# Cross attention: one of each pair's two turned contexts is made on chip by fp32 transposes instead of loaded

**Trace summary.** The page is one execution under the profiler, slowest core; times in us unless marked ns, Lnnn a source line. Parts: engine busy times, 40 slices in busy tenths (PEclk is TensorE's granted clock), DMA queues, the critical chain, the costliest instruction groups (busy, mean ns, idle before and its releaser), DMA issues.

```text
span 1188.9 us, 21062 instructions
## 1 busy us (share of the span) xinstructions
PE 1148.2 (97%) x8033; PEld 1014.5 (85%) x8033; DVE 638.4 (54%) x1197; ACT 406.6 (34%) x795; POOL 360.9 (30%) x404
## 2 busy tenths in 40 slices
PE   4899999999999999999999999999999999999996
PEld 2576785899999999999999998889998989999895
DVE  1666566565566566556556556684443535445242
ACT  1555554333333333333333333451221313122130
POOL 1334371231321222132132223262332514234151
PEclk8899999999999999999999999999999999999998
DMA  9999921101001010100001002540010101001000
GB/s 356 369 421 417 385 71 37 40 2 58 2 22 35 0 57 0 40 17 22 35 0 57 0 36 69 164 160 17 20 36 1 37 0 35 18 18 37 1 19 18
DMA packets 37522, 93.02 MB, mean 78 GB/s; under 512 B 7587, under 2 KB 12086, under 8 KB 32982
## 3 DMA queue, kind: packets, MB, share of 16 engines
q1 hardware_dynamic: 37462, 92.22, 20.9%
HBM read 74.91 MB, written 17.30 MB: 78 GB/s over the span
## 4 chain that ended last, share of the span: by engine, by line
PE 92%; DVE 2%; SPq 1%; issue 1%; DMA 1%; POOL 1%; ACT 0%; DVEq 0%; POOLq 0%; ACTq 0%
PE b_z L43 6%; PE b_z L45 6%; PE b_z L44 6%; PE b_prob L43 5%; PE b_prob L45 5%; PE b_score L43 5%; PE b_prob L44 5%; PE b_score L45 5%; PE b_score L44 5%; PE b_read L43 3%; PE b_free L43 3%; PE b_read L45 3%; PE b_free L45 3%; PE b_read L44 3%; PE b_free L44 3%; PE b_z L1119 2%
## 5 line engine op out<-in xcount | busy, mean ns | idle before, releaser
L796 POOL TENSOR_TENSOR m_rot<-m_rot,m_rot_b 128x512 f32<-128x512 f32 x32 | 41.4, 1292 | 414.1 <-DVE m_rot_b L952 414.1
L1450 POOL TENSOR_TENSOR f_hT_lo<-f_h,f_hT_hi 128x512 fp32r<-128x512 f32 x64 | 89.5, 1399 | 92.2 <-ACT f_hT_hi L1493 87.2
L45 PE MATMUL b_z<-m_zT_hi,m_wq_hi 128*128 128x256 f32 x384 | 108.8, 283 | 0.0
L43 PE MATMUL b_z<-m_zT_lo,m_wq_hi 128*128 128x256 f32 x384 | 108.7, 283 | 0.0
L44 PE MATMUL b_z<-m_zT_hi,m_wq_lo 128*128 128x256 f32 x384 | 108.7, 283 | 0.0
L1549 DVE TENSOR_TENSOR f_h<-f_h 128x512 f32<-128x512 f32 x64 | 72.7, 1136 | 61.7 <-ACT f_h L1488 61.7
L922 DVE TENSOR_TENSOR m_oT_lo<-b_z,m_oT_hi 128x512 fp32r<-128x512 f32 x64 | 41.2, 686 | 68.1 <-ACT m_oT_hi L881 67.2
L958 DVE SCALAR_TENSOR_TENSOR m_qT_lo<-b_z,m_q_bias,m_qT_hi 128x256 fp32r<-128x256 f32 x128 | 56.0, 479 | 38.5 <-ACT m_qT_hi L857 37.9
L1493 ACT CAST f_hT_hi<-f_h 128x512 fp32r<-128x512 f32 x64 | 39.7, 621 | 103.4 <-DVE f_h L1549 103.4
L45 PEld LDWEIGHTS b_z<-m_zT_hi,m_wq_hi 128*128 128x128 f32 x384 | 72.8, 190 | 0.0
L44 PEld LDWEIGHTS b_z<-m_zT_hi,m_wq_lo 128*128 128x128 f32 x384 | 72.8, 190 | 0.0
(11 more groups left out here) (243 smaller groups left out, 3643.1 us busy)
## 6 DMA issues: line engine op xcount, KB each, us to landing
x_ctx_in<-ctx_rows_dram SPq DMA_DIRECT2D x16, 1024.0 KB, 9.6
x_ctxT<-ctx_turned_dram SPq DMA_DIRECT2D x15, 1024.0 KB, 9.8
z_scratch<-x_zbuf SPq DMA_DIRECT2D x16, 288.0 KB, 8.7
m_raw<-attn_raw_dram SPq DMA_DIRECT2D x6, 768.0 KB, 11.0
m_z_in<-z_scratch SPq DMA_DIRECT2D x8, 576.0 KB, 3.7
x_x_all<-x_dram SPq DMA_DIRECT2D x16, 256.0 KB, 9.8
x_scratch<-x_x_all SPq DMA_DIRECT2D x16, 256.0 KB, 9.2
m_x<-x_scratch SPq DMA_DIRECT2D x8, 512.0 KB, 3.6
```

What stands on the lines that cost most here:

```text
L43: nc.tensor.matmul(out, lh, rl, start=first, stop=False)
L45: return nc.tensor.matmul(out, lh, rh, start=False, stop=last)
L796: q.tensor_tensor(rot[:], rot[:], rot_b[:], ALU.add).then_inc(s["rot_ready"], 1)
L1450: g.tensor_tensor(hT_lo[:, 2 * n:2 * n + 2].rearrange("p m n -> p (m n)"), h[:, n % 2], hT_hi[:, 2 * n:2 * n + 2].bitcast(F32).rearrange(" ...
```

**Timings so far.**

| what | value |
| --- | --- |
| time, median of 3 runs | 1192.51 us (1191.86 to 1192.58) |
| span of the profiled execution | 1188.9 us (no separate time of that execution is given) |
| PE busy / PEld busy | 1148.2 us (97%) / 1014.5 us (85%) |
| DVE / ACT / POOL busy | 638.4 us (54%) / 406.6 us (34%) / 360.9 us (30%) |
| mean granted TensorE clock | 0.988 of full speed |
| DMA | 93.02 MB, 78 GB/s over the span; 335 GB/s over the first 180 us |
| the chain that ended last | PE 92%, DVE 2%, SyncE's queue 1%, DMA 1% |

**Task.**

```python
scores = jnp.einsum('bsd,bmd->bsm', hidden_states, memory_tokens) * scale
scores = jnp.where(memory_mask[:, None, :], scores, neg_inf)
attn = jax.nn.softmax(scores, axis=-1)
readout = jnp.einsum('bsm,bmd->bsd', attn, memory_tokens)
...
x = x + _L0_xattn_ref(_layernorm(x, axis=-1), ctx_2048, mask_BxS2_bk0)
x = x + _L0_attn_ref(_layernorm(x, axis=-1), ...)
x = x + _L0_ffn_ref(_layernorm(x, axis=-1), ...)
```

**Modification.** Of each pair, only the first sequence's turned context is still loaded (`ctxT_in`, 0.5 MB per pair, ring of four). The second's is made from the rows that are loaded for the readout: eight fp32 transposes of 128x128 per pair into `b_free`, in two sets of four, the first copied to `ctxT_made` by ScalarE, the second by VectorE, before the scores of that pair. The ring of rows grows from four to five and its loads are issued one pair earlier; the loads ahead of the first slot are put in another order. `turn_vectors` and its copy move from slot 13 to slot 15.

```diff
--- before.py
+++ after.py
@@ -185,9 +185,10 @@
 
     sb, pair = mem.rest, mem.rest.pair
     x_all = nc.alloc_sbuf_tensor_at("x_x_all", [P, PAIRS, HID], F32, offset=mem.x_tiles)
-    RING = 4
-    ctxT = mem.contexts("ctxT", [P, RING, KH, 2 * CTX])
-    ctx_in = mem.contexts("ctx_in", [P, RING, KH, HID])
+    RING, ROWS = 4, 5
+    ctxT_in = mem.contexts("ctxT_in", [P, RING, KH, CTX])
+    ctxT_made = mem.contexts("ctxT_made", [P, 2, KH, CTX])
+    ctx_in = mem.contexts("ctx_in", [P, ROWS, KH, HID])
     ident = mem.ident
     w_hi = sb("w_hi", [P, KH, ZW], F32R)
     w_raw = nc.alloc_sbuf_tensor_at("x_w_raw", [P, KH, ZW], F32, offset=sb.at)
@@ -222,11 +223,13 @@
     q_rstd = sb("q_rstd", [P, 2])
 
     b_turn0, b_turn1, b_score, b_prob, b_read = banks.turn0, banks.turn1, banks.score, banks.prob, banks.read
+    b_ctx = banks.free
     b_z = [banks.z0, banks.z1]
 
     s = {n: ctx.enter_context(nc.semaphore("x_" + n)) for n in (
-        "x_loaded0 x_loaded1 masks_loaded small_loaded w_loaded ctxT_first0 ctxT_first1 "
-        "ctxT_loaded0 ctxT_loaded1 ctxT_loaded2 ctxT_loaded3 ctx_loaded0 ctx_loaded1 ctx_loaded2 ctx_loaded3 x1_stored0 x1_stored1 "
+        "x_loaded0 x_loaded1 masks_loaded small_loaded w_loaded ctx_first "
+        "ctxT_loaded0 ctxT_loaded1 ctxT_loaded2 ctxT_loaded3 ctx_loaded0 ctx_loaded1 ctx_loaded2 ctx_loaded3 ctx_loaded4 "
+        "x1_stored0 x1_stored1 ctx_turned0 ctx_turned1 ctxT_made0 ctxT_made1 "
         "z_stored0 z_stored1 pool_setup consts masks_built w_hi w_lo "
         "stats0 var0 eps0 rstd0 shift0 norm0 turned0 xT0 stats1 var1 eps1 rstd1 shift1 norm1 turned1 xT1_hi xT1_lo "
         "scored maxed exped inverted validated p_turned pT "
@@ -258,12 +261,21 @@
         def load_ctxT(p):
             if p >= RING:
                 sp.wait_ge(s["scored"], p - RING + 1)
-            sp.dma_start(ctxT[:, p % RING], A["ctx_turned"][p]).then_inc(s[f"ctxT_loaded{p % RING}"], 16)
+            sp.dma_start(ctxT_in[:, p % RING], A["ctx_turned"][p]).then_inc(s[f"ctxT_loaded{p % RING}"], 16)
 
         def load_ctx(p):
-            if p >= RING:
-                sp.wait_ge(s["read"], p - RING + 1)
-            sp.dma_start(ctx_in[:, p % RING], A["ctx_rows"][p]).then_inc(s[f"ctx_loaded{p % RING}"], 16)
+            if p >= ROWS:
+                sp.wait_ge(s["read"], p - ROWS + 1)
+            sp.dma_start(ctx_in[:, p % ROWS], A["ctx_rows"][p]).then_inc(s[f"ctx_loaded{p % ROWS}"], 16)
+
+        def load_first_ctx():
+            half = KH // 2
+            sp.dma_start(ctx_in[:, 0, half:], A["ctx_rows"][0, :, half:]).then_inc(s["ctx_first"], 16)
+            load_ctxT(0)
+
+        def load_rest_of_first_ctx():
+            half = KH // 2
+            sp.dma_start(ctx_in[:, 0, 0:half], A["ctx_rows"][0, :, 0:half]).then_inc(s["ctx_loaded0"], 16)
 
         def load_small():
             for half in range(2):
@@ -292,8 +304,8 @@
                 load_x(p + 3, 1 - par)
             if has(p + 4):
                 load_ctxT(p + 4)
-            if has(p + 3):
-                load_ctx(p + 3)
+            if has(p + 4):
+                load_ctx(p + 4)
             if p == 3:
                 w.load_keys(sp)
             if 4 <= p < 4 + w.QUERY_LOADS:
@@ -310,20 +322,20 @@
                 store_z(p - 3, 1 - par)
 
         load_x(0, 0)
-        for h in range(2):
-            sp.dma_start(ctxT[:, 0, 2 * h:2 * h + 2], A["ctx_turned"][0, :, 2 * h:2 * h + 2]).then_inc(s[f"ctxT_first{h}"], 16)
+        load_first_ctx()
         sp.dma_start(mask_u8[:], A["mask_BxS2_bk0"]).then_inc(s["masks_loaded"], 16)
         sp.wait_ge(s["pool_setup"], 2)
         sp.dma_start(picks[0:BATCH, 0:PAIRS].rearrange("p a n -> p (a n)"), A["picks"]).then_inc(s["masks_loaded"], 16)
         load_x(1, 1)
-        load_ctx(0)
+        load_ctx(1)
         load_ctxT(1)
+        load_rest_of_first_ctx()
         load_x(2, 0)
-        load_ctx(1)
+        load_ctx(2)
         load_ctxT(2)
         sp.dma_start(w_raw[:], A["w_latent"].rearrange("(k p) n -> p k n", p=P)).then_inc(s["w_loaded"], 16)
-        load_ctx(2)
         load_small()
+        load_ctx(3)
         load_ctxT(3)
         slots(slot)
         return dict(store_z=store_z, store_x1=store_x1)
@@ -401,6 +413,11 @@
             act.wait_ge(s["z_made"], 2 * p)
             a.copy(xnT1_hi[:].rearrange(flat), b_turn1[:]).then_inc(s["xT1_hi"], 1)
 
+        def turned_ctx(p):
+            act.wait_ge(s["ctx_turned0"], p + 1)
+            act.wait_ge(s["scored"], max(p - 1, 0))
+            a.copy(ctxT_made[:, p % 2, :, 0:P], b_ctx[:].rearrange("p (k n) -> p k n", k=KH)).then_inc(s["ctxT_made0"], 1)
+
         def exp(p):
             act.wait_ge(s["maxed"], p + 1)
             act.wait_ge(s["p_turned"], p)
@@ -434,6 +451,8 @@
             if has(p - 2):
                 turned1_hi(p - 2)
             exp(p)
+            if has(p + 1):
+                turned_ctx(p + 1)
             if has(p - 3):
                 scale_q(p - 3, 1 - par)
             if has(p + 1):
@@ -446,6 +465,7 @@
 
         norm(0, 0, xn0, x_all[:, 0])
         turned0(0)
+        turned_ctx(0)
         slots(slot)
         return dict(turned_probs=turned_probs, turned1_hi=turned1_hi, squares=squares, scale_q=scale_q,
                     norm1=lambda p: norm(1, p, xn1, x_all[:, p]))
@@ -492,6 +512,11 @@
             dve.wait_ge(s["xT1_hi"], p + 1)
             dve.wait_ge(s["z_made"], 2 * p)
             split(xnT1_lo[:].rearrange(flat), b_turn1[:], xnT1_hi[:].rearrange(flat), s["xT1_lo"])
+
+        def turned_ctx(p):
+            dve.wait_ge(s["ctx_turned1"], p + 1)
+            dve.wait_ge(s["scored"], max(p - 1, 0))
+            v.tensor_copy(ctxT_made[:, p % 2, :, P:2 * P], b_ctx[:].rearrange("p (k n) -> p k n", k=KH)).then_inc(s["ctxT_made1"], 1)
 
         def maximum(p):
             dve.wait_ge(s["scored"], p + 1)
@@ -538,9 +563,11 @@
             validate(p)
             if has(p - 3):
                 latent_kv(p - 3, 1 - par)
+            if has(p + 1):
+                turned_ctx(p + 1)
             if has(p - 2):
                 bias(p - 2, par)
-            if p == PAIRS - 3:
+            if p == PAIRS - 1:
                 w.columns(dve)
             if p == 1:
                 dve.wait_ge(s["w_hi"], 1)
@@ -585,52 +613,64 @@
                              k == 0, k == KH - 1)
                 mm.then_inc(s["z_made"], 1)
 
+        def turn_ctx(p, c):
+            if c == 0:
+                pe.wait_ge(s["ctx_first"] if p == 0 else s[f"ctx_loaded{p % ROWS}"], 16 * (p // ROWS + 1))
+                pe.wait_ge(s["ctxT_made1"], p)
+            else:
+                pe.wait_ge(s["ctxT_made0"], p + 1)
+            turn(b_ctx, ctx_in[:, p % ROWS, CTX // P + c]).then_inc(s[f"ctx_turned{c}"], 1)
+
         def score(p):
             pe.wait_ge(s["xT0"], p + 1)
             pe.wait_ge(s["exped"], p)
-            if p:
-                pe.wait_ge(s[f"ctxT_loaded{p % RING}"], 16 * (p // RING + (1 if p % RING else 0)))
+            pe.wait_ge(s[f"ctxT_loaded{p % RING}"], 16 * (p // RING + 1))
+            pe.wait_ge(s["ctxT_made0"], p + 1)
+            pe.wait_ge(s["ctxT_made1"], p + 1)
             for k in range(KH):
-                if p == 0 and k % 2 == 0:
-                    pe.wait_ge(s[f"ctxT_first{k // 2}"], 16)
-                for b in range(2):
+                for b, of in enumerate((ctxT_in[:, p % RING, k], ctxT_made[:, p % 2, k])):
                     rows = slice(SEQ * b, SEQ * b + SEQ)
-                    t.matmul(b_score[rows, 0:CTX], xnT0[:, k, rows], ctxT[:, p % RING, k, CTX * b:CTX * b + CTX],
-                             start=k == 0, stop=False)
+                    t.matmul(b_score[rows, 0:CTX], xnT0[:, k, rows], of, start=k == 0, stop=False)
             if p == 0:
                 pe.wait_ge(s["masks_built"], 1)
             t.matmul(b_score[:, 0:CTX], picks[:, p].bitcast(BF16), mask_rows, start=False, stop=True).then_inc(s["scored"], 1)
 
         def read(p):
             pe.wait_ge(s["pT"], p + 1)
-            pe.wait_ge(s[f"ctx_loaded{p % RING}"], 16 * (p // RING + 1))
+            pe.wait_ge(s[f"ctx_loaded{p % ROWS}"], 16 * (p // ROWS + 1))
             pe.wait_ge(s["x1_done"], p)
             chunks = CTX // P
             for c in range(chunks):
                 for b in range(2):
                     rows = slice(SEQ * b, SEQ * b + SEQ)
-                    mm = t.matmul(b_read[rows], pT[:, c, rows], ctx_in[:, p % RING, chunks * b + c],
+                    mm = t.matmul(b_read[rows], pT[:, c, rows], ctx_in[:, p % ROWS, chunks * b + c],
                                   start=c == 0, stop=c == chunks - 1)
             mm.then_inc(s["read"], 1)
 
         def slot(p, par):
             score(p)
+            if has(p + 1):
+                turn_ctx(p + 1, 0)
             if has(p - 2):
                 turn1(p - 2)
             if has(p - 1):
                 read(p - 1)
             if has(p + 1):
                 turn0(p + 1)
+                turn_ctx(p + 1, 1)
```

(7 more changed lines are left out.)

**Effect.** Slower: a run takes 1.0% more time than it did.

The changed kernel takes 1204.06 us (median of 4 runs, 1203.61 to 1205.53) against 1192.55 us before (4 runs, 1191.86 to 1193.22): slower by 11.5 us, ratio 1.0100, 95% interval 1.0086 to 1.0114. The profiled execution has a span of 1202.0 us and took 1203.79 us.

A forecast was written before the change was run, and what follows sets the result against it. The prediction took TensorE to bound slots 3 to 15 of cross attention. To 1192.5 us it added 11.4 (transposes), 0.5 (copy wait) and 0.6 (head, net): 1205.0 us, range 1200.5 to 1209.5.

The forecast's parts named there:

- TensorE bounds the slots, not the queues: Cross attention, slots 3 to 15: gapless TensorE sets the 8.40 us slot; freed bandwidth buys nothing there.
- The strongest counter-case: Full queues pace the slots: gain of 0.4 us in 12 slots, 2 us at the head, 1186 us; faster 0.04.
- The price of a transpose set: Slots 3 to 14: each set holds TensorE 0.53 or 0.42 us, two sets about 0.95 us per slot, 11.4 us.
- The hand-over to the copies: Cross attention: ScalarE's copy has to end before the second set of transposes; 0.5 us over the stage.
- The head of the stage, the gain: Ahead of slot 3: 1 MB less queued before the fourth x tile, 2.4 us at 417 GB/s.
- The head of the stage, the loss: New transposes and copies ahead of the first scores and between VectorE's steps of slots 1 and 2: some 3 us.
- The end: End of the cross-attention stage: nothing changes, no time added.

**Why the prediction was right.**

The main cause of the slowdown, shown by adding it alone to the kernel before: the cross attention takes its 16 pairs of sequences one to a slot, TensorE works without a gap from slot 3 to slot 15, and eight fp32 transposes per pair were put into that work. With the transposes alone, all loads kept and nothing copied, the slot went from 8.40 to 9.247 us, exactly that of the changed kernel, and the time from 1193.86 to 1203.33 us (1203.03 us for the changed kernel in the same series). Twelve slots times 0.847 us are 10.2 us of the measured 11.5 us (1192.55 to 1204.06 us; forecast 1205.0 us, range 1200.5 to 1209.5).

- **TensorE bounds the slots, not the queues.** This was read from a timeline in which matmul groups follow each other with no idle entry, against a DMA share of 1.02. It held. With only one sequence's turned context loaded, used for both sequences' scores, and no transposes the slot stayed at 8.40 us while the queues went from 417 to 339 GB/s. The strongest counter-case, a slot paced by full queues and a time of 1186 us, is refuted by that run.
- **The price of a transpose set.** The forecast took the distance between the starts of neighbouring groups, 0.42 and 0.53 us for four transposes, 0.95 us for two sets; the slot grew by 0.847 us. The listed duration of a set, 0.60 us, would have given 1.2 us per slot and 14.4 us in all. The term was too large by 1.2 us over the stage, because the 0.53 us came from a set ahead of the readout matmuls and a new set follows at 0.44 us. With one transpose of four left in each set the slot was 8.60 us: 0.108 us for each transpose taken out. The Trainium skill, "TensorE: Matmul & The Clock Gate", Part 4, puts a transpose of 128x128 in bf16 at about 275 ns in a kernel, as a duration; the fp32 rows here list 0.60 us for four and are spaced 0.44 us, so a duration is not what a further one costs here.
- **The hand-over to the copies.** The forecast set 0.5 us over the stage for the wait of the second set on ScalarE's copy of the first. In slots 3 to 14 it was nothing: the slot is the same with the copies and without them, and no PE row there waits. Ahead of slot 3 it was 0.9 us, once (the point on the loss). The Trainium skill, "TensorE: Matmul & The Clock Gate", Part 4, says of a transpose that its output goes to PSUM, so that a copy has to follow; the trace has those copies, 0.58 us on ScalarE and 0.69 us on VectorE per pair, and in slots 3 to 14 both fit into idle time.
- **The head of the stage, the gain.** The forecast had 2.4 us won by an earlier fourth x tile (the load of the fourth pair's activations, on which slot 3 hangs), 3 us lost to the new transposes and copies ahead of slot 3, and +0.6 us net. This step failed in both terms and in the sign of the net: slot 3 started 0.51 us earlier. The gain was 1.4 us, as VectorE took the tile up at 28.38 us (row below) instead of 29.76 us. The forecast had turned 1 MB less ahead of the load into time by the queue's rate. By the sizes of the issues, 10.1 MB stood in the queue up to and with this tile before, and 9.1 MB after. Until the tile was taken up the queues had moved 29.76 x 357 = 10.6 MB before and 28.38 x 355 = 10.1 MB after: 0.5 MB less and not 1 MB, so more of what was issued behind the tile had gone ahead of it. The Trainium skill, "DMA: Bandwidth & Descriptors", section "Two DMAs through the same engine are not ordered", says that nothing orders DMAs across the 16 engines; the trace agrees, as counted here.

```profile
28.38 0.69 DVE L484 BATCH_NORM_STATS2 x_stats<-x_x_all 128x6 f32<-128x512 f32 x1 [9.47 <-DMA x_x_all<-x_dram]
```

- **The head of the stage, the loss.** It was 0.9 us and not 3 us, and it is one wait. In slot 2 ScalarE copies the first set only behind its exponential, which waits for VectorE's maximum of the scores. TensorE stands until that copy is done, and the second set and the projection follow it (rows below). VectorE had its part of the projection's input ready at 40.54 us (39.86 + 0.68). Before, the projection started 0.04 us after that part; here it starts 0.94 us after it. The rest of the new work ahead of slot 3 cost nothing, since it fell into waits. From the pick-up of the fourth tile to slot 3 it is 15.88 us before, and 16.75 us in both profiles of the changed kernel and in the one with one transpose of four. No run takes the copies out of the head alone, so this is read from the traces.

```profile
39.98 0.47 ACT L425 ACTIVATE x_probs<-b_score,x_negmax 128x256 f32<-128x256 f32 x1 [1.73 <-DVE x_negmax L524]
40.44 0.58 ACT L419 COPY x_ctxT_made<-b_free 128x512 f32<-128x512 f32 x1
41.07 0.66 PE L591 MATMUL b_free<-m_ident,x_ctx_in 128*128 128x128 f32 x4 [0.99 <-ACT x_ctxT_made L419]
41.48 0.38 PE L43 MATMUL b_z<-x_w_lo,x_xnT_hi 128*128 128x288 f32 x1
```

- **The end.** That nothing changes behind slot 15 held for the work, not for the time of a single execution. The first profile of the changed kernel shows 3.1 us more in the second stage, from a stretch where the granted clock falls to 1.2 GHz (0.66 as mean of a 10 us window); in the second profile of the same kernel it is absent, and that stage takes 536.3 us, as before the change (536.2 us). That second profile has 6.8 us instead of 3.4 us at half the clock ahead of the second stage, and loses 1.65 us between slot 15 and that stage (51.26 against 49.61 us).

Set right, the terms are 1.2 us less for the transposes, 2.6 us less for the new work ahead of slot 3 and the wait for the copies together (0.9 us and not 3 + 0.5 us), and 1.0 us more for the smaller gain of the earlier tile. That is 2.8 us less, about 1202.2 us: the errors at the head partly cancelled. The measured 1204.06 us lies 1.9 us above that. The stretches at the lower clock differ by as much from one execution to the next, but their share of the 1.9 us stays open.

In the series of the experiments the medians differ by 9.2 us (1203.03 against 1193.86 us). That is close to the 9.4 us by which the second stage started later in the first profile (10.2 - 0.5 - 0.25), but it is no confirmation, as the two medians stand for different clocks. The 19 executions of the kernel before had mean granted clocks of 0.984 to 0.988 and took 1190.2 to 1196.51 us; all four of the changed kernel had 0.989. The five of the kernel before at 0.988 have a median of 1190.67 us, 12.4 us below. The slowdown is clear of this noise in both series, 9.2 to 12.4 us by what is compared; its size to a microsecond is not.

**What to carry to other kernels.**

Before trading bytes for work on an engine, look at which of the two has gaps in the stretch that counts: here the queues stood at a share of 1.0 beside a gapless TensorE, and 19% less rate bought a slot nothing while 0.85 us of transposes came through in full. Price an added group on a pipelined engine by the distance between starts of its like in the same position, not by its listed duration. A load's landing doesn't move by the bytes taken out ahead of it divided by the rate, since what stands behind it may move up. A hand-over that is hidden in the steady slots can still cost where a stage fills: look there for the one wait ahead of the first full slot.

**What the runs showed of the hardware.**

A stretch of the granted clock at half, which costs 3.1 us of span in the changed kernel, sits at the same place of the program (10 us into the second stage, where the windows of 10 us show 0.66 and 53 matmuls instead of 79) in four of the six profiles and is absent in two: present in the first profile of the changed kernel, with the transposes alone, with the loads alone and with one transpose of four, absent before and in the second profile of the changed kernel. Just ahead of it TensorE waits twice for a microsecond or more, as the timeline of PE of the changed kernel's first profile shows:

```profile
213.85 0.66 PE L1126 MATMUL b_read<-m_ident,m_rot_parts 128*128 128x128 f32 x4 [1.47 <-POOL m_rot_parts L841]
216.20 0.30 PE L1174 MATMUL b_turn<-m_keys,m_qT_hi 128*128 128x128 f32 x1 [1.26 <-issue]
```

The same two waits, 1.47 and 1.27 us, stand in its second profile, and before (1.47 and 1.26 us), where the clock stays at 1.00; so they do not suffice for the fall.

Between slot 15 and the second stage all six profiles have such a stretch: for 3.4 us in five, where it is 49.55 to 49.86 us from slot 15 to the second stage, and for 6.8 us in the second profile of the changed kernel, where it is 51.26 us. What sets the length is open.

The Trainium skill, "TensorE: Matmul & The Clock Gate", Part 1, says of a kernel's first matmuls that how many of them run at the lower clock differs from run to run of the same kernel. The two profiles of the changed kernel show such differences in the middle of a kernel too. A difference of 3 us between two single spans is therefore no finding here until the stage that holds it has been compared clock by clock.
